# Layer 0's expert blocks in pairs of 128-row pieces, three weight slots, biases inside the matrices, cubic roots and a newly found order

## The edit

Layer 0's blocks are also two pieces of 128 rows, each with its own expert's weights: 72 blocks for 78. Layer 0's weights are first copied within DRAM to a packed array, from which one transfer per piece takes them, as in layer 1. The weight ring has three slots in place of four. The biases of layer 0's projections and of layer 1's convolution and projections have no matmul of their own any more. ScalarE adds 1 to the transposed normalized activations as it copies them, and the matrices are changed once, at the start (`means` and both `shape` functions), so that a product with the shifted activations holds the bias; the gains of two norms are folded in as well. For that, matrices of column means are subtracted. VectorE's inverse root has one step as before and one of higher order in place of three steps; GpSimd's is as before. The list scheduler gets other costs and places, and after the three walks it makes 34 more, each from places shaken by a random number whose seed is in the text (`SHAKES`); the last one's order is taken.

```diff
 BT = 2 * P
-PIECE = (BT, P)
-PIECES = (1, 2)
+PIECE = (P, P)
+PIECES = (2, 2)
...
-W_RING, XB_RING, YB_RING, ROWS_RING = 4, 3, 3, 3
+W_RING, XB_RING, YB_RING, ROWS_RING = 3, 3, 3, 3
...
+ATT_AT = (-463, 151, 484, 581, 711, 479, 790, 1165, 1012, 1066, 832, 1136, 920, -695, 1454, 1677)
+OUT_AT = (-319, 256, 558, 664, 733, 400, 847, 990, 799, 1178, 939, 1142, 686, -840, 1515, 1687)
+MIX_AT = {0: (-477, -438, 145, -997), 1: (-1026, 1159, 150, 2486)}
...
+    def shaken(self, begun, latest, length, number):
+
+
+        def draw():
+            nonlocal number
+            number = (number * 1103515245 + 12345) % 2 ** 31
+            return number / 2 ** 31
+
+        for _ in range(3):
+            draw()
+        part = 1.0 if draw() < 0.5 else draw()
+        middle = draw() * length
+        width = 40 + draw() * draw() * 600
+        u = draw()
+        size = 1 + 30 * u * u
+        by_queue = {queue: draw() - 0.5 for queue in self.queues}
+        mix = draw()
+        of = {(queue[0], name): by_queue[queue] for queue, names in self.queues.items() for name in names}
+        places = {}
+        for key in self.stages:
+            v = draw() - 0.5
+            place = part * begun[key] + (1 - part) * latest[key]
+            if abs(begun[key] - middle) < width * 0.5:
+                place += size * (of[key] + mix * v)
+            places[key] = place
+        return places
...
+        ended, found = best
+        for number in SHAKES:
+            begun = {key: x - self.stages[key][0] for key, x in ended.items()}
+            ended, found = forth(self.shaken(begun, latest(ended), max(ended.values()), number))
+        return found
...
+    packed0 = nc.dram_tensor("packed0", (P, E0, 3 * F), FP32).ap()
...
-        bias_parts = sb("bias_parts", [PART_ROWS, R_END], BF16)
+        bias_parts = sb("bias_parts", [PART_ROWS, D], BF16)
...
-        w_ring = sb("w_ring", [P, W_RING, 2 * PACK])
+        w_ring = sb("w_ring", [P, W_RING, 2 * 3 * F])
...
+            sp.dma_start(packed0[:, :, 0:2 * F], wgu0[:, 0:E0, :]).then_inc(w0_packed, 16)
+            sp.dma_start(packed0[:, :, 2 * F:3 * F].rearrange("p e (f d) -> p e f d", d=D), wd0[:, 0:E0, :, :])\
+                .then_inc(w0_packed, 16)
...
-                    if layer == 0:
-                        sp.dma_start(to[:, 0:2 * F], wgu0[:, bass.ds(e, 1), :].squeeze(1)).then_inc(w_loaded[slot], 16)
-                        sp.dma_start(to[:, 2 * F:3 * F].rearrange("p (f d) -> p f d", d=D),
-                                     wd0[:, bass.ds(e, 1), :, :].squeeze(1)).then_inc(w_loaded[slot], 16)
-                    else:
-                        sp.dma_start(to, packed[:, bass.ds(e, 1), :].squeeze(1)).then_inc(w_loaded[slot], 16)
+                    sp.dma_start(to, (packed0, packed)[layer][:, bass.ds(e, 1), :].squeeze(1)).then_inc(w_loaded[slot], 16)
...
+                if r == 0:
+                    sp.wait_ge(w0_packed, 16 * 2)
...
+            def shape():
+
+                pe.wait_ge(prep_act, 1)
+                pe.wait_ge(row_ready, 1)
+                pe.wait_ge(means_ready, 1)
+                pe.wait_ge(w_shared, 32)
+                qkv1 = sm[:, S_WQ1:S_WQ1 + QKV]
+                nc.tensor.matmul(M0[:, 0:QKV], mean0, wqkv[:, :], start=True, stop=False)
+                nc.tensor.matmul(M0[:, 0:QKV], less_row[0:1, :], bias_row[0:1, R_QKV0:R_QKV0 + QKV],
+                                 start=False, stop=True)
+                nc.tensor.matmul(M1[:, :], mean0, shared_gu[:, :], start=True, stop=True)
+                nc.tensor.matmul(M2[:, 0:QKV], mean1, qkv1, start=True, stop=False)
+                nc.tensor.matmul(M2[:, 0:QKV], mean0[0:1, :], bias_row[0:1, R_QKV1:R_QKV1 + QKV],
+                                 start=False, stop=True)
+                conv, last = sm[:, S_CONV:S_CONV + TAPS * D], (TAPS - 1) * D
+                nc.tensor.matmul(AY[:, 0:last], mean_conv, conv[:, 0:last], start=True, stop=True)
+                nc.tensor.matmul(AY[:, last:], mean_conv, conv[:, last:], start=True, stop=False)
+                nc.tensor.matmul(AY[:, last:], mean0[0:1, :], bias_row[0:1, R_CONV:R_CONV + D], start=False, stop=True)\
+                    .then_inc(shape_done, 1)
...
-                    last = nc.tensor.matmul(M2[:, f * BT:(f + 1) * BT], w_ring[:, slot, F + f * P:F + (f + 1) * P],
-                                            xbT[:, b % 2, :], start=True, stop=True)
+                    for s in range(2):
+                        last = nc.tensor.matmul(M2[:, f * BT + s * P:f * BT + (s + 1) * P],
+                                                weights(slot, 0, s)[:, F + f * P:F + (f + 1) * P],
+                                                xbT[:, b % 2, s * P:(s + 1) * P], start=True, stop=True)
...
-                nc.tensor.matmul(bank[:, 0:QKV], xT[:, t * P:(t + 1) * P], wqkv[:, :], start=True, stop=False)
-                nc.tensor.matmul(bank[:, 0:QKV], ones_h[0:PART_ROWS, :], bias(R_QKV0, QKV),
-                                 start=False, stop=True).then_inc(qkv_done, 1)
+                nc.tensor.matmul(bank[:, 0:QKV], xT[:, t * P:(t + 1) * P], wqkv[:, :], start=True, stop=True)\
+                    .then_inc(qkv_done, 1)
...
-                    nc.tensor.matmul(bank[:, :], ones_h[0:PART_ROWS, :],
-                                     bias(R_CONV, D).unsqueeze(1).to_broadcast([PART_ROWS, TILES, D]),
-                                     start=True, stop=False)
                     for t in range(TILES):
                         s, at = t // (SEQ // P), (t % (SEQ // P)) * P
                         for tap in range(TAPS):
                             last = nc.tensor.matmul(bank[:, t * D:(t + 1) * D], m.convT[u][:, s, at + tap:at + tap + P],
                                                     sm[:, S_CONV + tap * D:S_CONV + (tap + 1) * D],
-                                                    start=False, stop=(t == TILES - 1 and tap == TAPS - 1))
+                                                    start=(tap == 0), stop=(tap == TAPS - 1))
...
-                                     sm[:, S_WQ1:S_WQ1 + QKV], start=True, stop=False)
-                    nc.tensor.matmul(bank[:, 0:QKV], ones_h[0:PART_ROWS, :], bias(R_QKV1, QKV),
-                                     start=False, stop=True).then_inc(q1_done[lane][u], 1)
+                                     sm[:, S_WQ1:S_WQ1 + QKV], start=True, stop=True)\
+                        .then_inc(q1_done[lane][u], 1)
...
-                nc.scalar.copy(xT, A1[:, :]).then_inc(xT_copied, 1)
+                nc.scalar.activation(xT, A1[:, :], ACT.Copy, bias=1.0).then_inc(xT_copied, 1)
...
-                                                    ACT.Identity, scale=col(C_GCONV), bias=col(C_BCONV))
+                                                    ACT.Copy, bias=1.0)
...
-                for _ in range(ROOT_STEPS):
-                    L.link(v.tensor_tensor(step, y, y, ALU.mult))
-                    L.link(v.scalar_tensor_tensor(step, step, -0.5, v_eps, ALU.mult, ALU.mult))
-                    L.link(v.scalar_tensor_tensor(y, step, 1.5, y, ALU.add, ALU.mult))
+                L.link(v.tensor_tensor(step, y, y, ALU.mult))
+                L.link(v.scalar_tensor_tensor(step, step, -0.5 * ROOT_PART, v_eps, ALU.mult, ALU.mult))
+                L.link(v.scalar_tensor_tensor(y, step, 1.5 * ROOT_PART, y, ALU.add, ALU.mult))
+                L.link(v.tensor_tensor(step, y, y, ALU.mult))
+                L.link(v.tensor_tensor(step, step, v_eps, ALU.mult))
+                L.link(v.scalar_tensor_tensor(step, step, -10 / 3 * ROOT_PART ** 2, step, ALU.add, ALU.mult))
+                L.link(v.scalar_tensor_tensor(y, step, 5.0 * ROOT_PART ** 4, y, ALU.add, ALU.mult))
...
+            def means():
+
+                dve.wait_ge(w_small, 48)
+                dve.wait_ge(constants, 2)
+                L.link(v.tensor_tensor(less_cols, cv[:, C_BCONV:C_BATTN + 1:2], cv[:, C_GCONV:C_GATTN + 1:2], ALU.subtract))
+                v.tensor_scalar(mean_conv, mean0, less_cols[:, 0:1], None, ALU.mult)
+                v.tensor_scalar(mean1, mean0, less_cols[:, 1:2], None, ALU.mult).then_inc(means_ready, 1)
+
+            def shape():
+
+                dve.wait_ge(shape_done, 1)
+                qkv1, conv = sm[:, S_WQ1:S_WQ1 + QKV], sm[:, S_CONV:S_CONV + TAPS * D]
+                v.tensor_tensor(wqkv[:, :], wqkv[:, :], M0[:, 0:QKV], ALU.subtract)
+                v.tensor_tensor(shared_gu[:, :], shared_gu[:, :], M1[:, :], ALU.subtract)
+                v.scalar_tensor_tensor(qkv1, qkv1, cv[:, C_GATTN:C_GATTN + 1], M2[:, 0:QKV], ALU.mult, ALU.add)
+                v.scalar_tensor_tensor(conv, conv, cv[:, C_GCONV:C_GCONV + 1], AY[:, :], ALU.mult, ALU.add)\
+                    .then_inc(shaped, 1)
```

More of the change, by code:

```diff
@@ L219, in walk @@
-        left = len(self.stages)
-        while left:
+        for _ in range(len(self.stages)):
             best = None
             for engine in self.ENGINES:
[L223 to L234, removed]
```

(64 more changed lines are left out.)

107 lines of the change are left out of this document (67 added, 40 removed).

## The computation

```python
# layer 0
xn = layernorm(x)
# q, k meet within one token, so the rotation cancels and the kernel leaves it out
q = xn @ Wq + bq;  kv = (xn @ Wdown + bdown) @ Wup + bup      # 16 heads of 8
att = softmax(einsum('bthd,btgd->bthg', rope(q), rope(k)) / sqrt(8))   # over heads, within a token
x0 = x + (einsum('bthg,btgd->bthd', att, v) @ Wout + bout)
# top 2 of 8 experts and a shared one, each 128 -> 256 -> 128
x0 += sum_top2(w * ((silu(xn @ w_gate[e]) * (xn @ w_up[e])) @ w_down[e])) \
      + (silu(xn @ ws_gate) * (xn @ ws_up)) @ ws_down
# layer 1
xn = layernorm(x0)
h = xn + causal_conv4(ln(xn) * g_c + b_c, conv_w) + conv_b
a = ln(h) * g_a + b_a;  q, k, v = a @ Wq.T + bq, a @ Wk.T + bk, a @ Wv.T + bv
h = h + (cumsum((cumsum(q) / n) * k) / n) * v
h = h + gelu((ln(h) * g_b + b_b) @ Wb.T + bb) @ Wu.T + bu
# top 2 of 14 experts, each 128 -> 256 -> 128 with biases
out = x0 + h + clip(xn + sum_top2(w * (gelu(xn @ w1[e] + b1[e]) @ w2[e] + b2[e])), -100, 100)
```

## The kernel as it stood

| | before |
|---|---|
| median of 3 runs | 1217.07 us |
| the profiled execution's own time | 1215.93 us |
| its span | 1214.1 us |
| TensorE matmul busy | 1021.8 us (84%), 5699 instructions |
| VectorE busy | 1073.0 us (88%) |
| ScalarE busy | 648.7 us (53%) |
| GpSimd busy | 676.1 us (56%) |
| DMA | 185.79 MB |
| mean granted TensorE clock | 0.921 of full speed |

### One profiled run, no edit

How to read it: one execution, slowest core, us unless ns; L and a number is a source line. 1 busy time by engine, 2 the same in 40 slices (tenths; PEclk the granted TensorE clock), 3 DMA queues, 4 the chain that set the end, 5 groups by cost and what they waited for, 6 DMA issues and landing times.

```text
span 1214.1 us, 18813 instructions
## 1 busy us (share of the span) xinstructions
PE 1021.8 (84%) x5699; PEld 781.1 (64%) x5699; DVE 1073.0 (88%) x1992; ACT 648.7 (53%) x1510; POOL 676.1 (56%) x704
## 2 busy tenths in 40 slices
PE   4766158999989899988918698899989899999996
PEld 3545136888768777666706365776777678866862
DVE  5698999999999899999999999989998999745725
ACT  3344125455354655466504547676667676666753
POOL 4188888881078761043878778300287725777425
PEclk9966779999999999999957898999899899999998
DMA  9970126775567343121112114874664778656862
GB/s 333 309 185 33 42 89 206 205 210 173 161 175 229 113 135 110 44 87 42 40 45 84 41 46 126 268 222 121 181 211 123 221 229 233 193 152 179 256 199 74
DMA packets 179779, 185.79 MB, mean 153 GB/s; under 512 B 23231, under 2 KB 136895, under 8 KB 179551
## 3 DMA queue, kind: packets, MB, share of 16 engines
q1 hardware_dynamic: 118191, 127.62, 35.5%
q0 software_dynamic: 16384, 33.59, 9.4%
q10 hardware_dynamic: 45104, 23.37, 6.6%
HBM read 128.98 MB, written 59.19 MB: 155 GB/s over the span
## 4 chain that ended last, share of the span: by engine, by line
DVE 50%; PE 24%; issue 12%; POOL 10%; ACT 3%; DMA 1%; POOLq 0%; DVEq 0%; ACTq 0%
DVE att_work L1628 8%; DVE att_work L1602 6%; DVE att_work L1619 6%; DVE att_work L1598 6%; POOL rows L975 6%; PE M L1098 5%; PE M L1066 4%; DVE act_b L1573 3%; POOL xs L962 2%; DVE x_all L1645 2%; PE C L1028 2%; DVE ch_stats L1684 1%; DVE stats L1450 1%; PE C L987 1%; DVE att_work L1615 1%
## 5 line engine op out<-in xcount | busy, mean ns | idle before, releaser
L975 POOL DMA_INDIRECT rows<-ys,pos_u x256 | 284.7, 1112 | 213.3 <-DMA ys<-yb 106.1
L962 POOL DMA_INDIRECT xs<-xn_all,pos_u x256 | 320.3, 1251 | 104.3 <-issue 76.7
L1098 PE MATMUL M<-w_ring,act_b 128*128 128x128 f32 x1304 | 186.4, 287 | 0.9 <-ACT xbT L1284 0.9
L1066 PE MATMUL M<-xbT,w_ring 128*128 128x128 f32 (+1 forms) x992 | 177.7, 317 | 11.1 <-ACT xbT L1284 9.4
L1098 PEld LDWEIGHTS M<-w_ring,act_b 128*128 128x128 f32 x1304 | 165.6, 195 | 26.8 <-issue 15.6
L1066 PEld LDWEIGHTS M<-xbT,w_ring 128*128 128x128 f32 x992 | 143.2, 197 | 34.9 <-ACT xbT L1284 15.3
L1598 DVE TENSOR_TENSOR att_work<-att_work 128x2048 f32<-128x2048 f32 x64 | 144.8, 2286 | 0.0
L1619 DVE TENSOR_TENSOR att_work<-att_work 128x2048 f32<-128x2048 f32 x64 | 144.8, 2285 | 0.0
L1602 DVE TENSOR_REDUCE att_work<-att_work 128x256 f32<-128x2048 f32 x64 | 144.6, 2278 | 0.0
L1628 DVE TENSOR_REDUCE att_work<-att_work 128x128 f32<-128x2048 f32 x64 | 142.7, 2251 | 0.1
L1294 ACT ACTIVATE act_b<-M,w_ring 128x128 f32<-128x128 f32 x340 | 97.0, 368 | 51.3 <-PE M L1066 50.6
(11 more groups left out here) (282 smaller groups left out, 2003.0 us busy)
## 6 DMA issues: line engine op xcount, KB each, us to landing
w_ring<-packed SPq DMA_DIRECT2D x170, 289.0 KB
xb<-xs SPq DMA_DIRECT2D x163, 128.0 KB
ys<-yb ACTq DMA_DIRECT2D x163, 128.0 KB
w_ring<-wgu SPq DMA_DIRECT2D x78, 256.0 KB
xs<-rows SPq DMA_DIRECT2D x17, 640.0 KB, 8.6
w_ring<-wd SPq DMA_DIRECT2D x78, 128.0 KB
x_all<-x SPq DMA_DIRECT2D x8, 512.0 KB, 11.8
xs<-xn_all,pos_u POOLq DMA_INDIRECT x256, 2.3
```

The lines of the kernel that those rows point to most:

```text
L962: pool.indirect_dma_start(xs[ROUTES[r][2]], bass.IndirectOffsetOnAxis(ap=pos_u[:, s, t:t + 1], axis=0), xn_all[:, t, :], None).then_inc(sc ...
L975: pool.indirect_dma_start(rows[:, n % ROWS_RING, t, s, :], None, ys[r], bass.IndirectOffsetOnAxis(ap=pos_u[:, s, at:at + 1], axis=0))\
L1066: last = nc.tensor.matmul(M1[:, f * BT + s * n:f * BT + (s + 1) * n], weights(slot, layer, s)[:, f * P:(f + 1) * P], xbT[:, b % 2, s * n:( ...
L1098: last = nc.tensor.matmul(bank[:, t * D:(t + 1) * D], act_b[:, b % 2, f, t * P:(t + 1) * P], down[:, f * D:(f + 1) * D], start=(layer == 0 ...
```

## Measured

New time over old: 1.0718, so slower.

The changed kernel takes 1302.92 us (median of 4 runs, 1297.29 to 1312.91); the kernel before took 1217.7 us beside it (1215.84 to 1219.36). The ratio is 1.0718, with a 95% interval of 1.0683 to 1.0753: 7.2% slower, where 2.1% faster was forecast. The profile is of the slowest of the four runs, 1312.91 us.

A forecast was written before the change was run, and what follows sets the result against it. VectorE was taken to set the pace up to about 1018 us, then TensorE. The sum was 1217 - 17 (bias matmuls) - 7 (VectorE) - 3 (order) + 2 (slots and bytes) = 1192 us, range 1170 to 1214.

The forecast's parts named there:

- three slots for four, and twice the weight bytes for a layer 0 block: Weight loads: both together cost perhaps 2 us, since at a DMA share of 0.63 loads still fit.
- The forecast's own way to be slower: Tail: with three slots some 40 blocks each wait 1 us for weights, some in layer 0 too; 1230 us; slower: 0.10.
- The bias matmuls, 17 us: Layer 1 on TensorE: 27 us of bias matmuls leave a stage TensorE bounds from 1020 us on; 17 us saved as time.
- The new products at the start: At the start, ahead of the attention: the new products cost about 5 us.
- VectorE's 7 us: VectorE before 1018 us: 4 us fewer block products, 7 us fewer root operations, 3.5 us added weight shaping; 7 us less.
- The new order, 3 us: Order of stages: saves 3 us, since VectorE's idle time there is already small.
- the smaller pieces: Layer 0 gate and up in 128-column pieces cost little: a gate takes 1.05 us now, layer 1's such gate 1.12 us.

## Looking back

### Why the prediction was wrong

The forecast was 1192 us (1170 to 1214), faster with a chance of 0.86; the kernel took 1302.92 us.

**Main cause: the weight ring went from four slots to three.** In the kernel before, that one number alone changed the time from 1216.79 to 1297.82 us, 81 us, where the whole change lost 86. In the changed kernel, with layer 0's second down matrix left out so that four slots fit, the fourth slot took the time from 1279.58 to 1210.91 us, 68.7 us. TensorE's gate matmul, the first to read a block's weights, waited 99.4 us in the changed kernel where it had waited 1.6 us. So the 86 us are 68.7 us for the slot and 23 us for a sixth of layer 0's weight bytes (so much with three slots), less 6 us: with the slot back and those bytes left out the changed kernel is 6 us faster than the one before.

**The step that failed: the forecast gave three slots for four, and twice the weight bytes for a layer 0 block, 2 us together, since the DMA share was 0.63.** The slot alone cost 68.7 to 81 us, and with three slots a sixth of layer 0's bytes cost 23 us more. A share of bandwidth was read for a question of latency. The slot that a gate matmul needs is freed by a down matmul, and from there SyncE's issue (0.7 us until the first, 1.4 us for the two) and the landing (3.2 to 4.2 us) take 6.1 us. A round is TensorE's work for one block, 3.3 us at 302.53 to 305.83 us: gate, transposes, up, and the down matmul of the block before. Since a block's down matmul comes a round behind its gate, a ring of S slots leaves S - 2 rounds for the reload: 6.6 us with four slots, 3.3 us with three. With four, the latency is just covered; with three 2.8 us are lacking. They are made up by the waits on both sides of the round, which each block shares with its neighbour, so a dense stretch loses some 1.4 us a block. This is an estimate from the trace; the two waits there (1.12 and 1.68 us) sum to it, and the mean of the 61 waits, 1.6 us, is near it. The kernel before showed how little was left, in a row of SyncE's waits that the forecast does not show (L831 is the read of a block's expert number, ahead of its load):

```profile
SPq L831 <- PE M L1098: 372.0, 132, 16.9
```

132 times, for 163 blocks, SyncE stood idle until a down matmul (L1098) freed a slot. So most loads already went out at the first moment the ring allowed, and taking a slot put that moment off by a round. The Trainium skill, DMA: Bandwidth & Descriptors, "Rules for kernel authors", has the rule: issue the DMA early and wait on its semaphore late, so that the fixed cost overlaps. The 81 us that one slot less cost agree: there the ring forbade the early issue. The same page's fit in "Anatomy of one DMA" (2.0 us and bytes / 436e3, for DMAs issued from GpSimd) gives an estimate of 2.9 us for 384 KB; these loads from SyncE took 4.0 us in the changed kernel, and the measurement decides.

**The forecast's own way to be slower was the right one, and too small.** It said that with three slots some 40 blocks of the tail would wait 1 us each for their weights, and so would some in layer 0, for 1230 us in all; it was given little chance. For the tail that sum came out, partly by luck, as fewer blocks waited longer: 25 waits, 40.7 us, after 620 us. Layer 0 was what it left without a size: 36 waits, 58.7 us, between 160 and 620 us. They delay VectorE as well, which the forecast had setting the pace there by itself: it waited 43.9 us for the up products of the blocks where it had waited 6.5 us, and its last weighted sum of the attention starts at 1058.7 us for 996.3 us. So some 62 us were lost up to the end of the attention and 35 us behind it (read from the profile of the slowest run). To the waits comes the clock: the granted clock was 1.00 in the round ahead of a 3.54 us wait and 0.50 in the gate group behind it, which took 2.05 us where 1.06 us is usual. With the same work TensorE's busy time was 18 us higher with three slots than with four, 6.8 us of it at the gate (181.6 for 174.8 us). How much of the 18 us the clock makes is not shown: over the whole span it was 0.908 with three slots and 0.897 with four.

**The bias matmuls, 17 us, were over-sized.** The forecast took 17 us as time from 27 us of layer 1's bias groups, as if they lay in the stage that TensorE bounds. With the biases in the matrices, the cubic roots and the packed weights of layer 0 alone, the kernel took 1210.46 us, 6 us less than before. In the kernel before only 10.1 us of the 27.3 us lie after the attention (7.83 us of the projections', 2.29 us of the convolution's). Without them TensorE's busy time fell there by 7.0 us (202.51 to 195.49), and the time by 6.4 us. The busy time of a group is also more than what it holds up: of all bias groups' 49.6 us about 24 us came back (over the span TensorE's busy time fell by 13.5 us, with 10.6 us of new products in it), since a bias matmul is busy 0.33 us and the next matmul starts 0.17 us behind it.

**The new products at the start were named with about 5 us and left out of the sum.** They took TensorE 10.6 us, and in the kernel with these parts alone the first routing began 8.6 us later, at 51.20 us for 42.63 us. There they stand ahead of the routing on TensorE; in the changed kernel they stand behind it, and VectorE's attention begins later by less: its first weighted sum at 98.7 us for 95.9 us.

**VectorE's 7 us were right as work** (1073.0 to 1065.7 us). In the kernel with the parts alone the stretch from the first routing to the end of the attention was 4 us shorter; that the roots did this is not shown, and single runs of that kernel differ by up to 9 us.

**The new order, 3 us, and the smaller pieces:** the changed kernel with four slots and a sixth of layer 0's weight bytes left out took 1210.91 us, and the kernel with the other parts but the old order and pieces 1210.46 us. Together the two bring nothing that these runs can tell. Nothing was measured of each alone.

**The bytes:** leaving out a sixth of layer 0's weight bytes took the three-slot kernel from 1302.92 to 1279.58 us. That with three slots a longer landing falls on TensorE is the likely reason: the 384 KB loads landed after 4.0 us in the one and 3.4 us in the other, and the gate waits were 99.4 and 85.0 us. What the full bytes would cost with four slots stays open, since they don't fit.

**The schedule was made for a shorter delay**, 4.5 us from the freed slot to its next use where the trace has 6.1 and 6.4 us. Made again with 6.0 us, from the same places and seeds, the kernel took 1328.92 us, 26 us more. So putting the right number in does not bring the time back with these places and seeds; whether a new search with it would win some back was not tried.

### What to carry to other kernels

How deep a prefetch ring has to be was here a question of latency against work, and the DMA share did not show it. To judge a ring, take the time from the event that frees a slot to the first use of the new data, issue and landing included, and ask how many rounds of the engine that uses the data the ring leaves for it. If the issuing queue already waits for freed slots in most rounds, as here in 132 of 163, the ring is fully used, and a slot less is likely to show. And before a group's busy time on a pipelined engine is booked as gain, ask in which stretch its instructions stand, which engine sets the pace there, and how soon behind one of them the next instruction starts.

### What the runs showed of the hardware

Two loads issued back to back by SyncE, each behind the read of its expert number, took 1.42 to 1.77 us to issue in the rows shown. From the packed copies in DRAM each landed 3.4 to 4.2 us after its issue (medians of six kernels' loads), for 256 KB nearly the same as for 384 KB (3.6 and 3.4 us in one kernel). In the kernel before with three slots, layer 0's loads straight from the inputs landed after 2.7 us (256 KB) and 2.8 us (128 KB), and its loads from the packed copy (289 KB) after 3.5 us. What makes that difference is not shown.

The clock fell behind waits for weights. The granted clock was 1.00 over the round behind a wait of 1.12 us, 0.62 over 307.5 to 309.2 us behind one of 1.68 us, 0.54 over the gate group behind one of 2.68 us, and 0.50 over that behind one of 3.54 us; TensorE had been busy at 1.00 ahead of each. Gate groups of eight records took 1.69 us behind the 1.68 us wait, 1.92 us behind the 2.68 us one and 2.05 us behind the 3.54 us one, where 1.06 to 1.13 us is usual. Behind the last the granted clock was still 0.51 over 10 us in which TensorE was busy all the time, and 1.00 in the 5 us after those.
